# Two layers of adaLN, attention and FFN on one core: one activation and one block of transposes change places in the attention loop

**Trace summary.** How to read it: one execution, slowest core, us unless ns; L and a number is a source line. 1 busy time by engine, 2 the same in 40 slices (tenths; PEclk the granted TensorE clock), 3 DMA queues, 4 the chain that set the end, 5 groups by cost and what they waited for, 6 DMA issues and landing times.

```text
span 1268.6 us, 21055 instructions
## 1 busy us (share of the span) xinstructions
PE 1081.4 (85%) x6294; PEld 759.1 (60%) x6294; DVE 995.0 (78%) x2422; ACT 868.8 (68%) x2278; POOL 609.6 (48%) x1059
## 2 busy tenths in 40 slices
PE   8999968884896479999999999999979688888885
PEld 7888833331443257777777777777767345555544
DVE  6887758886877557888878888787875779999984
ACT  3545568786985246777777777777755778888872
POOL 2345326652566534444444444443311356667764
PEclk9999979997998689999989999998985889999998
DMA  7335220433986443333333443343315337666733
GB/s 244 112 103 114 88 92 9 188 139 100 365 261 192 105 107 88 103 101 97 100 96 95 106 100 100 94 102 78 84 48 120 71 79 166 167 166 167 166 100 117
DMA packets 116290, 156.37 MB, mean 123 GB/s; under 512 B 9296, under 2 KB 99536, under 8 KB 114640
## 3 DMA queue, kind: packets, MB, share of 16 engines
q1 hardware_dynamic: 115632, 155.03, 44.7%
q10 hardware_dynamic: 544, 0.00, 0.0%
HBM read 111.22 MB, written 27.00 MB: 109 GB/s over the span
## 4 chain that ended last, share of the span: by engine, by line
PE 39%; DVE 11%; ACT 7%; issue 7%; POOL 3%; DMA 1%; POOLq 0%; SPq 0%; DVEq 0%; ACTq 0%
PE t_bk L2039 8%; PE t_fB L2053 7%; PE t_fA L2053 6%; PE t_fB L2108 4%; PE t_bk L2026 4%; PE t_bk L1396 4%; DVE t_o L2371 2%; PE t_bk L2101 2%; PE t_fB L1417 1%; DVE t_hsum L2355 1%; DVE t_qt L1629 1%; ACT t_ysq L2161 1%; DVE t_bmax L1636 1%; PE t_fB L2090 1%; ACT t_vbd L1461 1%
## 5 line engine op out<-in xcount | busy, mean ns | idle before, releaser
L1396 PE MATMUL t_bk<-k_w12g,t_ut 128*128 128x512 f32 x256 | 127.2, 621 | 0.7 <-ACT t_ut L1517 0.7
L412 POOL TENSOR_SCALAR s_hleak<-s_hring,k_leak 128x128 f32<-128x128 f32 x128 | 48.2, 376 | 100.2 <-ACT s_hring L367 91.7
L1973 POOL TENSOR_TENSOR t_qk<-t_y,t_fac 128x512 f32<-128x512 f32 x64 | 67.6, 1088 | 54.3 <-DVE t_fac L2429 54.3
L2053 PE MATMUL t_fA<-k_wqkv,t_ut 128*128 128x512 f32 (+1 forms) x256 | 91.2, 499 | 1.2 <-ACT t_ut L2144 1.2
L2053 PE MATMUL t_fB<-k_wqkv,t_ut 128*128 128x512 f32 (+1 forms) x256 | 90.9, 498 | 0.0
L280 PE MATMUL s_gsum<-s_hring,k_w0t 128*128 128x128 f32 x512 | 77.9, 295 | 8.0 <-ACT s_hring L367 3.3
L1396 PEld LDWEIGHTS t_bk<-k_w12g,t_ut 128*128 128x128 f32 x256 | 50.9, 200 | 54.9 <-issue 50.3
L715 PE MATMUL a_pg<-a_xq,k_wgt 128*128 128x512 bf16 x192 | 59.0, 390 | 25.7 <-DVE k_own L809 15.7
L757 ACT ACTIVATE a_silu<-a_pg,k_wxscale 128x512 f32<-128x512 f32 x96 | 64.5, 688 | 23.7 <-PE a_pu L715 22.0
L2026 PE MATMUL t_bk<-t_qbd,t_kpar 64*128 64x128 f32 x1024 | 77.1, 292 | 4.0 <-DMA t_qbd<-t_qt 2.7
L2371 DVE TENSOR_TENSOR t_o<-t_bk,t_rden 64x128 f32<-64x128 f32 x256 | 74.0, 289 | 8.3
(11 more groups left out here) (380 smaller groups left out, 3114.8 us busy)
## 6 DMA issues: line engine op xcount, KB each, us to landing
t_scb<-g_rows SPq DMA_DIRECT2D x64, 256.0 KB, 4.8
t_shb<-g_rows SPq DMA_DIRECT2D x64, 256.0 KB, 5.6
hidden_rows<-k_own SPq DMA_DIRECT2D x6, 1536.0 KB, 5.4
s_xrow<-in_x_dram SPq DMA_DIRECT2D x16, 512.0 KB, 3.6
k_hs<-s_hring SPq DMA_DIRECT2D x16, 512.0 KB, 3.1
b_xin<-in_x_dram SPq DMA_DIRECT2D x16, 512.0 KB, 4.6
x_rows<-b_xout SPq DMA_DIRECT2D x16, 512.0 KB, 5.3
t_xf<-x_rows SPq DMA_DIRECT2D x16, 512.0 KB, 4.0
```

Of the source, the lines that this page charges most:

```text
L1396: last = nc.tensor.matmul(z.fW[:, j, :], z.ut[:, c, j * P:(j + 1) * P], k["w12g"][:, c, :], start=False, stop=(c == C - 1))
L1973: pool.tensor_tensor(qk[:, j, :].rearrange("p (h d) -> p h d", d=HD), y[:, j, 0:2 * D].rearrange("p (h d) -> p h d", d=HD), fac[:, 3 * j:3 ...
L2053: last = nc.tensor.matmul(dst[:, w0:w1], ut[:, c, j * P:(j + 1) * P], k["wqkv"][:, c, w0:w1], start=(c == 0), stop=(c == C - 1))
```

**Old kernel.**

- median of 3 runs: 1274.2 us (1272.36 to 1277.17)
- profiled execution: 1270.44 us
- its span, first to last instruction: 1268.6 us
- mean granted clock of PE: 0.935
- busy: PE, DVE, ACT, POOL: 1081.4, 995.0, 868.8, 609.6 us
- matmul, weight load, DVE, ACT, POOL share: 85%, 60%, 78%, 68%, 48%

**Computes.**

```
ada = t_emb @ w_ada + b_ada
sh_msa, sc_msa, g_msa, sh_mlp, sc_mlp, g_mlp = split(ada, 6)
xn = layer_norm(logmap0(x))
xm = expmap0(xn * (1 + sc_msa) + sh_msa)
q, k, v = _to_heads(plin(xm, w_q, b_q)), _to_heads(plin(xm, w_k, b_k)), _to_heads(plin(xm, w_v, b_v))
scores = einsum('bhqd,bhkd->bhqk', logmap0(q), logmap0(k)) / sqrt(16)
out_h = expmap0(einsum('bhqk,bhkd->bhqd', softmax(scores), logmap0(v)))
attn_out = plin(_from_heads(out_h), w_o, b_o)
x = mobius_add(x, expmap0(g_msa * logmap0(attn_out)))
# then the MLP of the block in the same manner, and the linear layer
```

**Change tried.** ACT: `square_y(3)` moves ahead of `exponentials(2)`. PE: the output transposes become `turn_o(0)` and `turn_o(1)`, those of queries and keys `turn_qk(0)` and `turn_qk(1)`, and their order is `turn_o(0)`, `turn_qk(0)`, `turn_o(1)`, `turn_qk(1)`. The projection waits for the first copy of `ot` before its row tiles 0 and 1, and for the second before 2 and 3, not for both at the start. ACT: the second copy of `ot` goes behind the two copies of the queries. No instruction that computes is added or removed.

```diff
+                def turn_o(half):
+                    pe.wait_ge(s["o_ready"], 2 * ((i - 1) * GB + 4 * (half + 1)))
+                    for e in range(4 * half, 4 * half + 4):
+                        last = nc.tensor.transpose(fB[:, e * P:(e + 1) * P], o[:, e, :], k["ident"][:, :])
+                    last.then_inc(s["otp_ready"], 1)
+
+                def turn_qk(half):
+                    for j in range(GT):
+                        if half == 0:
+                            pe.wait_ge(s["qk_ready"], i * GT + j + 1)
+                        for b in (2 * half, 2 * half + 1):
+                            last = nc.tensor.transpose(bk[b][:, j * P:(j + 1) * P], qk[:, j, b * P:(b + 1) * P], k["ident"][:, :])
+                            if j == GT - 1:
+                                last.then_inc(s["qkt_ready"], 1)
+
                 if mid:
                     if front:
                         pe.wait_ge(s["y_ready"], (i + 1) * GT)
-                    for e in range(GB):
-                        if e % 4 == 0:
-                            pe.wait_ge(s["o_ready"], 2 * ((i - 1) * GB + e + 4))
...
+                    turn_o(0)
                 if front:
                     if mid:
                         pe.wait_ge(s["exp_ready"], i * EPAIRS)
...
+                    turn_qk(0)
                 if mid:
-                    pe.wait_ge(s["ot_ready"], i * C)
+                    turn_o(1)
+                if front:
+                    turn_qk(1)
+                if mid:
                     for j in range(GT):
+                        if j % 2 == 0:
+                            pe.wait_ge(s["ot_ready"], (i - 1) * C + j // 2 + 1)
...
+                if front:
+                    square_y(3)
                 if mid:
                     exponentials(2)
                 if i == NG:
                     once(second.norms_u, 0)
                 if front:
-                    square_y(3)
                     act.wait_ge(s["tot_ready"], i + 1)
...
                 if mid:
-                    for cc in range(C):
-                        act.wait_ge(s["otp_ready"], (i - 1) * C + (cc + 1))
...
+                    turned_outputs(0)
                 if front:
                     for c_ in range(C):
                         act.wait_ge(s["qkt_ready"], i * (2 * C) + (c_ + 1))
...
                         nc.scalar.activation(qt[:, c_, :], bk[c_][:, :], ACT.Copy).then_inc(s["qts_ready"], 1)
+                if mid:
+                    turned_outputs(1)
+                if front:
                     for c_ in range(C):
```

More of the change, by code:

```diff
@@ L2086, in turn @@
                         pe.wait_ge(s["y_ready"], (i + 1) * GT)
-                    for e in range(GB):
-                        if e % 4 == 0:
-                            pe.wait_ge(s["o_ready"], 2 * ((i - 1) * GB + e + 4))
-                        last = nc.tensor.transpose(fB[:, e * P:(e + 1) * P], o[:, e, :], k["ident"][:, :])
-                        if e % 4 == 3:
-                            last.then_inc(s["otp_ready"], 1)
+                    turn_o(0)
                 if front:
@@ L2247, in turn, with turned_outputs @@
                     once(second.turned_u, 0)
+                def turned_outputs(cc):
+                    act.wait_ge(s["otp_ready"], (i - 1) * C + (cc + 1))
+                    nc.scalar.activation(ot[:, :, 4 * cc:4 * cc + 4, :].rearrange("p c e t -> p e c t"),
+                                         fB[:, cc * GR:(cc + 1) * GR].rearrange("p (e c t) -> p e c t", c=C, t=T), ACT.Copy).then_inc(s["ot_ready"], 1)
                 if mid:
-                    for cc in range(C):
-                        act.wait_ge(s["otp_ready"], (i - 1) * C + (cc + 1))
-                        nc.scalar.activation(ot[:, :, 4 * cc:4 * cc + 4, :].rearrange("p c e t -> p e c t"),
-                                             fB[:, cc * GR:(cc + 1) * GR].rearrange("p (e c t) -> p e c t", c=C, t=T), ACT.Copy).then_inc(s["ot_ready"], 1)
+                    turned_outputs(0)
                 if front:
```

**Effect.** Change in run time: -2.8%.

The changed kernel takes 1238.42 us (median of 4 runs, 1235.54 to 1240.96) beside 1274.43 for the kernel before: ratio 0.9716, 95% interval 0.9685 to 0.9747. It is 36 us faster; 25.5 were forecast. Its profiled execution took 1240.05 us, its span 1238.2.

What follows compares the result with a forecast made beforehand. PE was taken as the bound, through its waits for DVE's t_o. Gains of 14.25 + 7.3 + 0.7 + 0.5 + 0.7 = 23.5 us, plus 2.0 for the clock, gave 1274.2 - 25.5 = 1248.7 us; range 1246 to 1252, chance 0.62.

Steps and rivals of the forecast that it cites:

- The square: ACT's fourth square ahead of the third exponential: values(4) 0.95 us earlier in 15 turns, 14.25 us gained.
- the cover of 0.07 us: Third exponential, now later, still ends 0.07 us before scores 3 start in its bank, so PE is not delayed.
- The halves: PE's output transposes split around those of the queries: 0.61 us less lost in each of 12 turns, 7.3 us.
- the `t_qk`, `t_kpar` and `t_ot` covers: Reordered copies and transposes bring no new PE wait: t_qk covered by 0.7 us, t_kpar by 3.5, t_ot ready during projections.
- The 0.7 for the transfer of the queries: SP's query transfers start some 0.7 us sooner relative to PE, so one PE wait of 0.7 us goes.
- my 1.2: Last turns: query transfer and scores(0) of turn 16 come 0.5 us earlier; turn 16's projection wait loses 0.7 us.
- rival (c): Whole attention loop: PE is not the bound, closing its waits moves them elsewhere; 1270 to 1276 us, chance 0.05.
- the term for the clock: Turns 1 to 14: about one of three falls from 2.4 to 1.2 GHz goes, 2.0 us gained.
- my upper bound of 7.0: Most the clock could give if all three falls go: 5.8 us plus 0.61 in each of two turns.
- Rival (a): Turns 1 to 14: all three clock falls go, gain 30.5 us, time 1243.7 us, chance 0.13.

Runs made afterwards that it cites:

- the late exponential: Changed kernel with two further squares, whose result nobody reads, on ACT between the fourth square and the third exponential: 1247.09 us.
- the filler: Kernel before with eight identity transposes that nobody uses added on PE between scores(3) and values(4): 1264.07 us, ratio 0.9926.
- the second comparison: The kernel before and the changed kernel both run once more, unaltered: 1272.83 and 1237.13 us, ratio 0.9722.

**Why the prediction was wrong.**

**The square** was right: 0.95 a turn said, 0.96 measured, in 15 turns 14.4 us; the wait vanished from the profile, and the cover of 0.07 us is confirmed by the late exponential, which gives 0.06.

**The halves** were right in mechanism and too small: 0.61 a turn, measured 0.72. The 0.1 is that the two fours of transposes take 0.44 each without a wait, where I took 0.49 for the first and left the second at its 0.50. I counted 12 turns; without falls the two turns left out gain as well, so it is 14 x 0.72 = 10.1 us and not 7.3.

**No work took its place**: the `t_qk`, `t_kpar` and `t_ot` covers held. The 0.7 for the transfer of the queries has only weak support: that wait stands in one of the two profiles of the kernel before. At the ends the distance from `values(6)` of turn 14 to that of 16 fell from 68.9 to some 66.3, 2.6 us; 0.96 of it is the square's in turn 15 and 0.72 the halves' in turn 14, both counted above, so 0.9 stands beside my 1.2. That PE was the bound, and not DVE as rival (c) and the reading by weight-load busy time had it, is shown by the turn following PE's waits to 0.01 us (31.68 to 30.00 for 0.96 and 0.72).

**The step that failed is the term for the clock**: "I take about one fall fewer, 2.0". All falls of turns 1 to 14 went in the changed kernel's two profiles, and that is worth 9.3 us by the filler (6 to 13). It fails twice. I kept most falls since 12 turns had the same wait and no fall. That shows only that the wait alone does not decide; it does not say that falls come without it. In turns 1 to 14 there was no fall in any of the ten profiles in which that wait was closed or filled, and eight in the three profiles with it. And my upper bound of 7.0 came from one execution with short falls: 5.8 us there, 11.9 in the next. Why most turns with the wait had no fall, no run here shows.

The sum by these figures: 14.4 + 10.1 + 9.3 + 0.7 + 0.9 = 35.4 us against 36.0 and, in the second comparison, 35.7. As the price of the falls is known only to 3 or 4 us, the closeness is in part luck. What the falls cost in a given execution stays open; two profiles differ by 6 us, which is more than the spread of the changed kernel's four runs in the second comparison (1235.5 to 1237.9).

"TensorE: Matmul & The Clock Gate" (What's actually happening) of the Trainium skill says that the clock follows how busy the array has recently been. The traces agree as far as they go: eight falls behind a wait of 1.02 us, none where it was closed or filled. Rival (a), beside which the prediction names the page, is the case that came. Its 1243.7 is still 5 us high: 3.5 by the size of the falls and 1.6 by the halves.

**What to carry to other kernels.**

Where the chain of waits goes through PE, count a PE wait twice: what it lasts, and the stretches at half clock that begin behind it, if the trace has such; take their size from several executions and not from one. Ask whether the falls follow the wait's place in the turn; work that nobody uses, put into the wait, tells it at once. Where another engine set the time, at the ends of this attention, a higher clock was worth nothing that could be measured.

An instruction moved ahead on ACT costs what stands behind it only beyond the cover there; here the cover was less than 0.1 us, and the move paid in full because its end met PE just in time.

**What the runs showed of the hardware.**

Eight transposes in a wait of 1.02 us, in a loop in which PE is busy 95% of a turn (29.98 of 31.68 us), removed all falls of 13 turns: clock 1.00 from 470 to 900 us against 0.96 and 0.98. So transposes that nobody uses held the granted clock here; at the ends, too, it rose from 0.57 to 1.00 with them. In the one profile of the kernel with the late exponential a wait of 0.63 us ahead of `scores(3)`, 0.90 and 0.92 in two turns, brought none, while each of three profiles with the 1.02 us ahead of `values(4)` had two or three in 13 turns. Whether the length of the wait or its place makes the difference is open. Of two profiles of one kernel, one had three falls of 3.4 to 6.8 us and one three of 10.2.
